# Vectors loaded as columns, x on two queues by tiles, the gate product between the turns of x, and new orders of work

**Trace summary.** How to read it: one execution, slowest core, us unless ns; L and a number is a source line. 1 busy time by engine, 2 the same in 40 slices (tenths; PEclk the granted TensorE clock), 3 DMA queues, 4 the chain that set the end, 5 groups by cost and what they waited for, 6 DMA issues and landing times.

```text
span 55.4 us, 1192 instructions; the slowest of 8 cores (53.5 to 55.4 us)
## 1 busy us (share of the span) xinstructions
PE 50.9 (92%) x439; PEld 42.0 (76%) x439; DVE 27.8 (50%) x120; ACT 22.8 (41%) x50; POOL 19.2 (35%) x29
## 2 busy tenths in 40 slices
PE   2997999999999999999999998999999999999900
PEld 1673964999678879876787867898999889998600
DVE  2107542305059949579969989473554303413030
ACT  0090005350383927956630889673044602222000
POOL 4401600000008938989982897600026000000000
PEclk9999999999999999999999999999999999999998
DMA  0497799899998520000000000000000000200002
GB/s 0 113 281 124 231 321 306 269 318 368 291 175 248 186 96 15 0 0 0 0 0 12 0 0 0 0 0 6 12 0 0 0 0 19 76 0 0 0 3 92
DMA packets 3203, 4.93 MB, mean 89 GB/s; under 512 B 375, under 2 KB 1918, under 8 KB 3198
## 3 DMA queue, kind: packets, MB, share of 16 engines
q1 hardware_dynamic: 2960, 4.46, 28.2%
q10 hardware_dynamic: 238, 0.40, 2.2%
HBM read 4.60 MB, written 0.26 MB: 88 GB/s over the span
## 4 chain that ended last, share of the span: by engine, by line
PE 85%; DMA 6%; ACT 1%; ACTq 1%; DVE 1%; issue 1%
PE turn_bank L295 14%; PE score_bank L366 11%; PE score_bank L275 8%; PE av_bank L307 7%; PE score_bank L374 7%; PE turn_bank L224 7%; DMA row<-in_rows 6%; PE turn_bank L374 6%; PE sum_bank L224 3%; PE sum_bank L207 3%; PE sum_bank L319 3%; PE sum_bank L328 3%; PE av_bank L259 3%; PE av_bank L199 2%; PE turn_bank L213 2%; PE score_bank L219 2%
## 5 line engine op out<-in xcount | busy, mean ns | idle before, releaser
L763 POOL TENSOR_TENSOR masked<-masked,top 128x512 f32<-128x512 f32 x12 | 12.4, 1051 | 13.0 <-DVE top L634 13.0
L634 DVE CUSTOM_DVE_ANT_0 masked<-score_bank,mask_bias 128x256 f32<-128x256 f32 x32 | 11.5, 418 | 3.9 <-PE score_bank L275 3.9
L500 ACT ACTIVATE probsT<-turn_bank 128x512 f32<-128x512 f32 x16 | 8.9, 594 | 5.4 <-PE turn_bank L295 5.4
L295 PE MATMUL turn_bank<-ident,masked 128*128 128x128 f32 x64 | 9.1, 278 | 0.2 <-ACT probsT L500 0.2
L295 PEld LDWEIGHTS turn_bank<-ident,masked 128*128 128x128 f32 x64 | 7.1, 141 | 2.4 <-issue 1.0
L366 PEld LDWEIGHTS score_bank<-tT,w 128*128 128x128 f32 x56 | 7.0, 192 | 0.2
L366 PE MATMUL score_bank<-tT,w 128*128 128x128 f32 x56 | 7.1, 275 | 0.0
L514 ACT ACTIVATE hid<-score_bank,col_b 128x128 f32<-128x128 f32 x11 | 3.6, 365 | 8.1 <-PE score_bank L366 8.1
L199 PE MATMUL av_bank<-blank 128*128 128x256 f16 x21 | 5.1, 418 | 1.1 <-DVE blank L582 1.1
L275 PE MATMUL score_bank<-k_all,q_own 32*128 32x256 f32 x64 | 4.8, 400 | 0.0
L199 PEld LDWEIGHTS av_bank<-blank 128*128 128x128 f16 x21 | 2.8, 143 | 2.1 <-DVE blank L582 1.1
(11 more groups left out here) (72 smaller groups left out, 60.1 us busy)
## 6 DMA issues: line engine op xcount, KB each, us to landing
w<-in_W1T SPq DMA_DIRECT2D x1, 1024.0 KB, 10.8
w<-in_W2T SPq DMA_DIRECT2D x1, 1024.0 KB, 15.0
late_rows<-in_rows SPq DMA_DIRECT2D x1, 384.0 KB, 13.0
wk<-in_WkT SPq DMA_DIRECT2D x1, 256.0 KB, 3.4
mask_in<-in_mask SPq DMA_DIRECT2D x1, 256.0 KB, 6.5
wq<-in_WqT ACTq DMA_DIRECT2D x1, 256.0 KB, 6.3
wv<-in_WvT SPq DMA_DIRECT2D x1, 256.0 KB, 6.6
ctx<-in_ctxT SPq DMA_DIRECT2D x1, 256.0 KB, 7.8
```

The costliest lines, as they stand in the source:

```text
L295: last = pe.transpose(dst[:, j, k, :], masked[:, i % RING, j, k * P:(k + 1) * P], ident[:, :])
L500: act.activation(probsT[:, i % RING, :, :, :], src, ACT.Exp, scale=sign / ROOT).then_inc(exp_done, 1)
L634: dve.tensor_tensor_reduce(masked[:, ring, j, :], halves(score_bank[i % STRIPS])[:, j, :], mask_bias[:, t, :], 1.0, LOWEST, ALU.add, ALU.m ...
L763: pool.tensor_tensor(masked[:, ring, :, :], masked[:, ring, :, :], top[:, ring, :].unsqueeze(2).to_broadcast([P, DUO, S]), ALU.subtract).t ...
```

**Timings so far.**

| what | value |
|---|---|
| time, median of 3 runs | 57.22 us (57.1 to 57.53) |
| time of the profiled execution | 57.14 us |
| its span, slowest of 8 cores (core 3) | 55.4 us (the cores: 53.5 to 55.4) |
| TensorE (PE) busy | 50.9 us, 92% |
| VectorE (DVE) busy | 27.8 us, 50% |
| ScalarE (ACT) busy | 22.8 us, 41% |
| GpSimd (POOL) busy | 19.2 us, 35% |
| mean granted TensorE clock, core 3 | 0.995 |
| share of the chain that ended last | PE 85%, DMA 6% |

**Computes.**

```python
def _self_attn(x, mask, ...):
    q = (x @ Wq.T + bq).reshape(b, s, H, HD)        # k and v in the same way
    score = jnp.einsum('bshd,bthd->bhst', q, k) / math.sqrt(HD)
    score = score + (1.0 - mask[:, None, :, :]) * -1000000000.0
    p = jax.nn.softmax(score, axis=-1)
    o = jnp.einsum('bhst,bthd->bshd', p, v).reshape(b, s, d)
    return o @ Wo.T + bo
tgt1 = _layer_norm(tgt, g1, be1)
tgt = tgt + _self_attn(tgt1, mask, Wq, bq, Wk, bk, Wv, bv, Wo, bo)
tgt = tgt + (memory @ Wg.T + bg)
tgt1 = _layer_norm(tgt, g2, be2)
ff = jax.nn.relu(tgt1 @ W1.T + b1) @ W2.T + b2
return tgt + ff
```

**Modification.** The vectors g1, be1, bq, bk, g2, be2 and b1 are laid out as columns in HBM and come by one load on ScalarE's queue; bv is spread over the partitions by a load. The turning of the rows, its copy, the spreading of bv and five warming products go, and six warming products are added at the start. A tile now holds 128 neighbouring tokens, and each queue loads one tile of x. ctx goes ahead of wk on SyncE's queue and wg ahead of wq on ScalarE's; mask and wo move to ScalarE's queue. The gate products stand between the turns of x. Scores(0) goes ahead of the other queries, values(1) goes back, and the later orders of all engines are set anew.

```diff
 
-
-
-COLUMN_VECTORS = ("b1",)
-ROW_VECTORS = ("g1", "be1", "bq", "bk", "g2", "be2", "bv", "bo", "bg", "b2")
-N_TURNED = 6
-R_BV, R_BO, R_B2 = 6, 7, 9
-N_ROWS = R_BV + 1
-C_G1, C_BE1 = 0, 1
-C_BQ, C_BK, C_G2, C_BE2 = (2 * N_TURNED + n for n in range(2, N_TURNED))
+COLUMN_VECTORS = ("g1", "be1", "bq", "bk", "g2", "be2", "b1")
+C_G1, C_BE1, C_BQ, C_BK, C_G2, C_BE2, C_B1 = range(0, 2 * len(COLUMN_VECTORS), 2)
+N_COLS = C_B1 + NF
+ROW_VECTORS = ("bv", "bo", "bg", "b2")
+R_BV, R_BO, R_BG, R_B2 = range(len(ROW_VECTORS))
 
 
 SUB_ON_SCALAR = (2, 6, 10, 14)
 
-WARM_UP = 16
+WARM_UP = 22
...
 
...
-    x_t, mask_t, out_t = (v.rearrange("(p t) d -> p t d", t=NT) for v in (x, mask, out))
+    x_t, mask_t, out_t = (v.rearrange("(t p) d -> p t d", p=P) for v in (x, mask, out))
 
     with ExitStack() as stack:
         def sb(name, shape, dt=F32):
...
@@ -174,18 +165,15 @@
 
         @block.sync
         def _(sp):
-            sp.dma_start(x_in[0:P // 2, :, :], x_t[0:P // 2]).then_inc(x_loaded, 16)
-            sp.dma_start(wk[:, :, :], wkT.rearrange("(p k) n -> p k n", k=NK)).then_inc(wk_loaded, 16)
-            sp.dma_start(mask_in[:, :, :], mask_t).then_inc(mask_loaded, 16)
-            sp.dma_start(wv[:, :, :], wvT.rearrange("(p k) n -> p k n", k=NK)).then_inc(wv_loaded, 16)
+            sp.dma_start(x_in[:, 0, :], x_t[:, 0, :]).then_inc(x_loaded, 16)
             sp.dma_start(ctx[:, :, :], ctxT.rearrange("(p k) n -> p k n", k=NK)).then_inc(ctx_loaded, 16)
-            sp.dma_start(wg[:, :, :], wgT.rearrange("(p k) n -> p k n", k=NK)).then_inc(wg_loaded, 16)
-            sp.dma_start(wo[:, :, :], woT.rearrange("(k p) n -> p k n", p=P)).then_inc(wo_loaded, 16)
+            sp.dma_start(wk[:, :, :], wkT.rearrange("(k p) n -> p k n", p=P)).then_inc(wk_loaded, 16)
+            sp.dma_start(wv[:, :, :], wvT.rearrange("(k p) n -> p k n", p=P)).then_inc(wv_loaded, 16)
+            sp.dma_start(bv_row[:, :], rows[R_BV:R_BV + 1, :].to_broadcast([P, D])).then_inc(bv_loaded, 16)
             sp.dma_start(w1[:, :, :], w1T.rearrange("(k p) n -> p k n", p=P)).then_inc(w1_loaded, 16)
             sp.dma_start(late_rows[:, :, :],
                          rows[R_BO:R_B2 + 1, :].unsqueeze(0).to_broadcast([P, 3, D])).then_inc(late_rows_loaded, 16)
             sp.dma_start(w2[:, :, :], w2T.rearrange("(k p) n -> p k n", p=P)).then_inc(w2_loaded, 16)
-            sp.dma_start(col_b1[:, :], cols).then_inc(b1_loaded, 16)
             for t in range(NT):
                 sp.wait_ge(y_done, t + 1)
                 sp.dma_start(out_t[:, t, :], y[:, t, :]).then_inc(y_stored, 16)
...
@@ -198,25 +186,12 @@
                 for _ in range(products):
                     pe.matmul(av_bank[:, 0:D], blank[:, 0:P], blank[:, :], start=True, stop=True)
 
-            def turn_rows():
-
-                pe.wait_ge(ident_done, 1)
-                pe.wait_ge(rows_loaded, 16)
-                for n, channels in enumerate(("r (p k) -> r k p", "r (k p) -> r k p")):
-                    for k in range(NK):
-                        last = pe.matmul(cols_bank[:, N_TURNED * (2 * n + k):N_TURNED * (2 * n + k + 1)],
-                                         row[:, :].rearrange(channels, k=NK)[:, k, :], ident[0:N_ROWS, 0:N_TURNED],
-                                         start=True, stop=True)
-                last.then_inc(cols_turned, 1)
-
-            def spread_bv():
-                pe.matmul(bv_bank[:, 0:D], ident[0:N_ROWS, R_BV:R_BV + 1].to_broadcast([N_ROWS, P]), row[:, :],
-                          start=True, stop=True).then_inc(bv_spread, 1)
-
             def turn_x(t):
+                if t == 0:
+                    pe.wait_ge(ident_done, 1)
                 pe.wait_ge(xhat_done, t + 1)
                 for k in range(NK):
-                    last = pe.transpose(xt_bank[t][k][:, 0:P], xhat[:, t, k, :], ident[:, :])
+                    last = pe.transpose(xt_bank[t][k][:, 0:P], xhat[:, t, k * P:(k + 1) * P], ident[:, :])
                 last.then_inc(xt_turned, 1)
 
...
@@ -234,7 +209,6 @@
             def first_keys(t):
                 if t == 0:
                     pe.wait_ge(wk_loaded, 16)
-                    pe.wait_ge(bv_copied, 1)
                 else:
                     pe.wait_ge(xt0_done, 2)
                     pe.wait_ge(xt1_done, 2)
...
@@ -244,12 +218,12 @@
 
             def other_queries():
 
-                pe.wait_ge(cols_copied, 1)
+                pe.wait_ge(q_done, DUO)
                 project(other_q_bank[:, S:S + P], wq, 0, of_tile(1))
                 project(other_q_bank[:, 0:S], wq, 1, slice(0, S)).then_inc(q_ready, 1)
 
             def other_keys():
-                pe.wait_ge(q_done, DUO)
+                pe.wait_ge(k0_done, 1)
                 project(other_k_bank[:, 0:S], wk, 1, slice(0, S)).then_inc(k_ready, 1)
 
             def values(t):
...
@@ -284,9 +258,9 @@
                 else:
                     pe.wait_ge(sub_done, i + 1 - on_scalar)
                 if i == 0:
+                    pe.wait_ge(q_done, 3 * DUO)
+                elif i == 1:
                     pe.wait_ge(k1_done, 1)
-                elif i == 1:
-                    pe.wait_ge(k0_done, 1)
                 else:
                     pe.wait_ge(exp_done, i - 1)
                 dst = turn_bank[i % 2][:, :].rearrange("p (j k q) -> p j k q", j=DUO, k=NT)
...
@@ -314,9 +288,8 @@
                 if t == 0:
                     pe.wait_ge(ctx_loaded, 16)
                     pe.wait_ge(wg_loaded, 16)
-                    pe.wait_ge(q_done, 3 * DUO)
                 for k in range(NK):
-                    pe.matmul(halves(sum_bank)[:, t, :], ctx[:, k, :].rearrange("p (n t) -> p t n", t=NT)[:, t, :], wg[:, k, :],
+                    pe.matmul(halves(sum_bank)[:, t, :], ctx[:, k, of_tile(t)], wg[:, k, :],
                               start=t == 0 and k == 0, stop=False, skip_group_check=True)
 
...
@@ -377,28 +350,25 @@
 
             pe.wait_ge(blank_set, 1)
             keep_warm(WARM_UP)
-            turn_rows()
-            keep_warm(3)
             turn_x(0)
-            spread_bv()
+            gate(0)
             turn_x(1)
-            keep_warm(2)
+            gate(1)
 
             first_queries()
             first_keys(0)
             first_keys(1)
-            other_queries()
             scores(0, 0)
             scores(0, 1)
+            other_queries()
             other_keys()
             values(0)
-            values(1)
             turn_scores(0)
             scores(1, 0)
             scores(1, 1)
             turn_scores(1)
             turn_scores(2)
-            gate(0)
+            values(1)
             turn_scores(3)
             turn_scores(4)
             scores(2, 0)
@@ -408,47 +378,46 @@
             apply_v(0, 0)
             apply_v(0, 1)
             turn_scores(7)
-            gate(1)
-            apply_v(1, 0)
-            apply_v(1, 1)
             scores(3, 0)
             scores(3, 1)
             turn_scores(8)
-            project_outputs(0, 0)
+            apply_v(1, 0)
+            apply_v(1, 1)
             turn_scores(9)
             turn_scores(10)
+            project_outputs(0, 0)
+            turn_scores(11)
             project_outputs(0, 1)
-            turn_scores(11)
             turn_scores(12)
-            turn_scores(13)
             apply_v(2, 0)
             apply_v(2, 1)
-            turn_normalized(0)
+            turn_scores(13)
             turn_scores(14)
             turn_scores(15)
-            first_layer(0, 0)
+            turn_normalized(0)
+            project_outputs(1, 0)
             apply_v(3, 0)
             apply_v(3, 1)
+            first_layer(0, 0)
+            first_layer(0, 1)
             second_layer(0, 0)
-            project_outputs(1, 0)
-            first_layer(0, 1)
             project_outputs(1, 1)
             second_layer(0, 1)
             first_layer(0, 2)
+            second_layer(0, 2)
             first_layer(0, 3)
-            second_layer(0, 2)
+            turn_normalized(1)
             second_layer(0, 3)
-            turn_normalized(1)
             second_layer(0, 4)
             second_layer(0, 5)
             second_layer(0, 6)
-            second_layer(0, 7)
             first_layer(1, 0)
             first_layer(1, 1)
+            first_layer(1, 2)
+            second_layer(0, 7)
             second_layer(1, 0)
+            first_layer(1, 3)
             second_layer(1, 1)
-            first_layer(1, 2)
-            first_layer(1, 3)
             second_layer(1, 2)
             second_layer(1, 3)
             second_layer(1, 4)
...
@@ -460,14 +429,10 @@
         @block.scalar
         def _(act):
             def copy_xt(t):
-                act.wait_ge(cols_copied, 1)
+                act.wait_ge(cols_loaded, 16)
                 act.wait_ge(xt_turned, t + 1)
                 act.activation(xT[:, 0, of_tile(t)], xt_bank[t][0][:, 0:P], ACT.Identity, scale=column(C_G1, 0),
                                bias=column(C_BE1, 0)).then_inc(xt0_done, 1)
-
```

(85 more changed lines are left out.)

**Effect.** The edit cost 4.5% of the run time.

The changed kernel takes 60.46 us (median of 4 runs, 59.44 to 61.81) against 57.22 us (57.1 to 57.53). The ratio is 1.0448 with a 95% interval of 1.0312 to 1.0583: it is slower, and the time lies outside the range of the prediction.

The account below looks back on a forecast made before the run. TensorE was taken to bound the kernel: first queries 1.2 us earlier and 1.74 us off the middle gain 2.9 us, less about 0.7 us for k_all, net about 2.2: 57.2 to 55.0 us, between 54.1 and 56.6 in 8 of 10.

Parts of the forecast that it names:

- the landing of wq: Ahead of the first queries: wq, issued at about 3 us, lands at about 9.3 us, just about in time.
- TensorE stands idle: Ahead of the first queries, if wq, the copies of x and the table load are held up by 3 us or more.
- So its work in this stretch counts in full: From 5.05 us on, TensorE's waits hold almost only its own products; first queries start 1.2 us earlier.
- The normalized x: Start of TensorE's real work: first tile of normalized x ready at 6.34 us.
- the gate products: Pulled forward behind the turns of x, 0.87 us each: done at 8.94 us, about 9.1 with hand-overs.
- The wait for k_all: Between first keys and first scores: TensorE waits for k_all, 0.48 us and two hand-overs, about 0.7 us.
- 1.74 us of gate products: Middle of the attention: moving the two gate products forward rids it of 1.74 us.
- The other side: Column-load pieces or six ScalarE issues delay loads by 3 us or more: 58.0 us; slower by over 1% has 0.08.

**Why the prediction was wrong.**

**The main cause.** The loads put ahead of wq (ctx and wg, with mask and wo on ScalarE's queue behind it) let wq land at 12.25 us on the slowest core instead of 8.6 us, and the first queries start at 12.30 us instead of 10.06 us. Behind that wait, in which TensorE stands idle for 2.7 us, its granted clock falls from 1.00 to 0.50 until 19 us. The late start is shown by the load order alone, put into the kernel before: 59.8 us (ratio 1.0371, 1.0288 to 1.0454), with a slowest core at a clock of 0.999 or 1.000 in two of four runs. The clock is shown by twelve products on zeros in the wait of the changed kernel with its loads and gate products put back: 57.16 us with them (ratio 0.9886, 0.9749 to 1.0024; two of its five runs, with a core still at 0.94, took 60.2 us), 60.34 us without. The mask, moved behind wq, landed late too, which cost some 1.9 us on the cores whose clock stayed up.

**The sum, by what was measured** (core 0 of the changed kernel against core 3 of the kernel before, both the slowest of their execution):

| term | us | from |
|---|---|---|
| first queries start later | +2.2 | 12.30 against 10.06 us |
| shorter way from there to the end, at full clock | -1.6 | 43.7 us (core 0, w1, late_rows and w2 held back) against 45.3 us |
| clock at 0.50 for some 6 us, with the late mask inside it | +2.9 | 46.6 against 43.7 us, core 7 and core 0 with those loads held back, in one execution |
| span | +3.5 | 58.9 against 55.4 us |

**The step that failed: the landing of wq.** The prediction took wq's old 6.3 us from issue to landing and let wq land "as late after its new issue", at about 9.3 us, "just about in time". It was issued sooner than thought (2.15 us), but took 10.1 us instead of 6.3 us. A time from issue to landing belongs to what else is under way: ahead of it on its own queue now stood wg and the columns, and beside it SyncE's queue sent ctx, wk, wv, bv and already w1. With w1, late_rows and w2 held back, the median of the landings over the cores fell from 9.7 to 8.1 us for wq and from 13.4 to 9.2 us for the mask. So the other queue's loads took part of the engines that ScalarE's queue needed. The Trainium skill, DMA: Bandwidth & Descriptors, Queues, rings and completion order, says the same: each DMA engine takes turns between the queues, packet by packet, and both queues use the same 16 engines. The traces agree in so far as the landing of wq came down from 9.7 to 8.1 us. What is left over the 6.1 us of the kernel before (median) was not taken apart.

**The step that was left out: the clock.** The prediction had "TensorE stands idle" only as time lost. It can cost as much again afterwards: with w1, late_rows and w2 held back, a core that waited 2.2 us between its gate products and its first queries took 46.6 us from there to the end, and a core that waited 0.8 us took 43.7 us, so the fallen clock cost 2.9 us. The Trainium skill, TensorE: Matmul & The Clock Gate, HAM oscillation — how this bites in real kernels, tells of the same: a wait for a DMA between stretches of products throttles the clock again and the next stretch starts at half. The traces agree (granted clock 1.00, then 0.50 from the landing of wq on). But the length of the wait did not settle it alone: with w1 loaded in pieces of 1 KB, one core waited 2.74 us for wq and kept 1.00, and another waited 1.99 us and lost it.

**The term that was missing: the mask.** The change moved the mask's load behind wq on ScalarE's queue, and the prediction gave that no term. The lines are of core 3 of the kernel before, and then of core 2 of the changed kernel, which kept its clock:

```profile
mask_in<-in_mask SPq DMA_DIRECT2D x1, 256.0 KB, 6.5
```

```profile
15.64 0.43 DVE L569 TENSOR_SCALAR mask_bias<-mask_in 128x512 f32<-128x512 f32 x1 [3.72 <-DMA mask_in<-in_mask]
18.06 0.66 PE L269 MATMUL turn_bank<-ident,masked 128*128 128x128 f32 x4 [1.61 <-POOL masked L718]
```

The mask landed at 8.44 us before (issued at 1.94 us), and at 14.2 to 17.5 us on the cores of the changed kernel. On core 2 VectorE waited for it until 15.64 us, GpSimd for VectorE, and TensorE for GpSimd for 1.61 us. The two cores that kept their clock took 45.5 and 45.7 us from the first queries to the end, against 43.6 to 43.7 us with w1, late_rows and w2 held back and the mask there by 12.9 us: some 1.9 us for the late mask. On a core with a fallen clock it added nothing that shows: 46.3 to 46.6 us with the late mask, 46.6 us with the mask at 12.4 us. The two losses overlap, so curing one leaves the other. With twelve products on zeros ahead of the first queries and the loads left as they were, the one run in which every core kept its clock still took 58.77 us.

**"So its work in this stretch counts in full" was wrong between 5.05 and 10.27 us.** The prediction counted every product taken out there as time won, 1.2 us in all. The chain of waits showed TensorE without a gap there, but wq landed only at 8.6 us, behind it. Most of the removed work (row turning 1.84 us, bv, five warming products) stood in a wait that exists anyway. With the loads as before and that work gone, the queries started at 8.8 to 10.1 us, as in the kernel before (8.7 to 10.3 us), the clock fell, and the kernel took 60.34 us. A chain names only the wait that ended last; the next one lay 1.5 us below it.

**What held, and what was luck.** The normalized x was ready early (5.56 us, forecast 6.34 us), but TensorE then waited 1.26 us for wg, and the gate products were done at 9.6 us (forecast 8.94 us). The wait for k_all was 0.67 us (forecast 0.7 us). The rest of the kernel ran shorter at full clock by 1.6 us, where the terms of the prediction (1.74 us of gate products less 0.7 us) gave 1.0 us. Most of that is luck: the twelve products of the first queries and keys took 1.60 us at full speed instead of 2.77 us, 1.2 us that no term of the prediction had, so the terms that it had gave some 0.4 us. All this is worth little as long as one core in eight loses its clock, for the time is that of the slowest core.

**The other side was named, and priced too low.** The prediction's way to a slower time, wq held up by 3 us (12.3 against 9.1 us is what came), stood at 58.0 us, and slower by over 1% had a chance of 8%. It had neither the clock nor the mask in its price, and the time came out at 60.46 us. It blamed the small pieces of the column load, or six issues on ScalarE's queue; neither was tested, and what was measured is the new order and the other queue's loads.

**Left open.** With the loads back, wq was issued 0.6 us sooner than in the kernel before (1.67 against 2.30 us) and still landed later (9.1 against 8.4 us, medians over the cores). The pieces of 1 KB, the columns, and x by tiles were not tried one by one. No run held back the mask alone; its part is read from cores of several kernels, with one profile of each. Why one wait for wq lost the clock and a longer one kept it is open too.

**What to carry to other kernels.**

Before work is taken out of a stretch without gaps, look up when the next load that the stretch waits for lands: only work above that line is a gain, and what lies below it may be what keeps TensorE's clock up, as here. When loads are reordered, work out each landing anew from the bytes ahead of it on both queues, and put the big, late ones behind a wait on the early ones. Look at the slowest core's granted clock first: on eight cores it takes one whose clock fell to set the time. When a kernel has two losses at one place, expect the cure of one to bring less than its size.

**What the runs showed of the hardware that was not expected.**

The granted clock of a row can be 1.00 while TensorE runs at half speed. On core 3 of the kernel before the windows from 9 to 13 us say 1.00, but the loads of weights and the products there take as long as on cores whose windows say 0.50 (1.2 GHz). The answer on the line that projects, of core 3 before and of core 2 after (duration ns min/median/max, first and last start us):

```profile
L224 PEld LDWEIGHTS turn_bank<-xT,wq x4: 333/333/337, 9.8 to 10.5; 128*128 128x128 f32 x4
L224 PE MATMUL turn_bank<-xT,wq x4: 421/421/421, 10.1 to 10.7; 128*128 128x128 f32 x4
```

```profile
L199 PEld LDWEIGHTS turn_bank<-xT,wq x12: 186/191/192, 9.8 to 14.1; 128*128 128x128 f32 x12
```

In the kernel before, 16 warming products, a gap of 0.4 us and the small row products did not bring core 3 to full speed in time: its twelve products of queries and keys took 2.77 us up to 12.83 us, and only the first scores, at 14.62 us, took the 1.15 us of full speed. In the changed kernel with w1, late_rows and w2 held back, behind 22 warming products in one run, they took 1.60 us on core 0. So the duration of a known product says more on the speed than the mean clock. Cores of the kernel before at "0.968" (53.5 to 53.6 us) were ahead of those at "1.000" (54.6 to 54.8 us): they turned the rows in 1.05 us instead of 1.84 us, at full speed already, started their first queries some 1.4 us sooner, and lost the clock once afterwards.

Filler that ends too soon helps only in part: with w1, late_rows and w2 held back and eight products on zeros ahead of the first queries, no core was under 0.96 in 5 of 10 runs, and the five others were 1.8 to 3.3 us longer than the shortest of these.
